# State products placed beside scores and weights; a reordered second norm with the last row in three parts

## What was changed

The state's products of step j-1 are issued at the head of step j, just before its scores, rather than behind the outputs of step j-1; their copies by VectorE stand ahead of the masks and those by ScalarE behind `act_ke`, while odd cores keep the place of `prefix_state`. In the second norm the negated mean is built up in one-column tensor_scalar operations, partly on GpSimd and as soon as each sum is there; the operations from the scale on (`ln2_rows`) are issued one expert pair later. The last chunk's row is normalized and stored in three parts of 768, 512 and 768 columns, the 512 ones stored from ScalarE's queue.

```diff
--- before.py
+++ after.py
@@ -306,6 +306,10 @@
     def gdma(out, in_, sem, waits=()):
         P.wait("gpsimd", waits)
         return P.inc("gpsimd", sem, lambda g: g.dma_start(out=out, in_=in_), 16)
+
+    def sdma(out, in_, sem, waits=()):
+        P.wait("scalar", waits)
+        return P.inc("scalar", sem, lambda g: g.dma_start(out=out, in_=in_), 16)
 
     def ydma(out, in_, sem, waits=()):
         P.wait("sync", waits)
@@ -959,7 +963,11 @@
 
         wi = j - 2 if 0 <= j - 2 < NIT else None
         ai = j if j < NIT else None
+
         toks = []
+        a_st = None
+        if 0 < j <= NIT and c > 0:
+            a_st = state_update(j - 1)
         if ai is not None:
             toks.append(pe_scores(ai))
         if wi is not None:
@@ -967,8 +975,12 @@
         if ai is not None:
             pk = pe_prep(ai)
             act_ke(ai, pk)
+        if a_st:
+            st_s1[j] = state_out_v(j, False, a_st)
         if toks:
             dve_masks(wi, ai, toks)
+        if a_st:
+            state_out_s(j, a_st, st_s1[j])
         if j == NIT:
             dve_ot(j - 3)
         for post in pend_g:
@@ -982,9 +994,7 @@
         b_np = pe_num_den(j) if j < NIT else None
         b_o = pe_outputs(wi) if wi is not None else None
         b_st = None
-        if j < NIT and c + 1 < NM:
-            b_st = state_update(j)
-        elif j < NIT and g + 1 < NG and NPF:
+        if j < NIT and c + 1 == NM and g + 1 < NG and NPF:
             b_st = prefix_state(g + 1)
         b_ct = pe_ct(j - 1) if 0 <= j - 1 < NIT else None
         b_ot = pe_ot(j - 3) if 0 <= j - 3 < NIT else None
@@ -994,7 +1004,7 @@
         if b_np:
             r2 = sm_den(j, b_np)
         if b_st:
-            st_s1[j + 1] = state_out_v(j + 1, c + 1 == NM, b_st)
+            st_s1[j + 1] = state_out_v(j + 1, True, b_st)
         if b_np:
             o3 = sm_max(j, b_np, r2)
         if b_ct:
@@ -1220,21 +1230,34 @@
         ms = [u_bank(c, 2 * h2 + i, bank) for i, bank in enumerate(parts)]
         if split:
             u_part(c, 1, 1024, 512, parts[0][:, :], [ms[0]])
-            ln2_early(c)
+            ln2_second(c)
+            behind.pop(0)()
             u_part(c, 2, 1536, 512, parts[1][:, :], [ms[1]])
         else:
             t = u_part(c, h2, h2 * 1024, 1024, two[:, 0:1024], [ms[1]])
+            if h2 == 0:
+                ln2_first(c)
             for bank in parts:
                 set_free(bank, t)
 
-    early = {}
-
-    def ln2_early(c):
+    firsts = {}
+
+    def ln2_first(c):
 
         u, q = us[c % 3], uq[c % 3]
-        e0 = v_ts1(q.ap(4, 1), q.ap(0, 1), eps_ap, ALU.add, [sums[(c, 0)][1]])
-        s0 = v_tt(u.ap(4, 1), u.ap(0, 1), u.ap(1, 1), ALU.add, [sums[(c, 0)][0], sums[(c, 1)][0]])
-        early[c] = (s0, e0)
+        a0, q0 = sums[(c, 0)]
+        p0 = gop(lambda e: e.tensor_scalar(u.ap(4, 1), u.ap(0, 1), -1.0 / D, nb1.ap(c, 1), ALU.mult, ALU.subtract),
+                 [a0, *ln_tok[c], *s_used.get(c % 3, [])])
+        e0 = gop(lambda e: e.tensor_scalar(q.ap(4, 1), q.ap(0, 1), eps_ap, None, ALU.add),
+                 [q0, *s_used.get(c % 3, [])])
+        firsts[c] = (p0, e0)
+
+    def ln2_second(c):
+
+        u = us[c % 3]
+        p0, e0 = firsts[c]
+        p1 = v_ts(u.ap(4, 1), u.ap(1, 1), -1.0 / D, u.ap(4, 1), ALU.mult, ALU.add, [p0, sums[(c, 1)][0]])
+        firsts[c] = (p1, e0)
 
     def ln2(c, split):
 
@@ -1242,19 +1265,22 @@
         m, u, q = mv[c], us[b], uq[b]
         last_ = 2 if split else 1
         a1, q1 = sums[(c, last_)]
+        p0, e0 = firsts[c]
+        nd = v_ts(u.ap(5, 1), u.ap(last_, 1), -1.0 / D, u.ap(4, 1), ALU.mult, ALU.add, [a1, p0])
         if split:
-            a0, e0 = early[c]
-        else:
-            a0, q0 = sums[(c, 0)]
-            e0 = v_ts1(q.ap(4, 1), q.ap(0, 1), eps_ap, ALU.add, [q0])
-        mu = v_ts(u.ap(5, 1), u.ap(4 if split else 0, 1), u.ap(last_, 1), 1.0 / D, ALU.add, ALU.mult, [a0, a1])
-        d = v_ts1(u.ap(6, 1), u.ap(5, 1), nb1.ap(c, 1), ALU.add, [mu])
-        if split:
-            e0 = v_tt(q.ap(4, 1), q.ap(4, 1), q.ap(1, 1), ALU.add, [e0, sums[(c, 1)][1]])
-        nv = v_stt(q.ap(5, 1), u.ap(6, 1), u.ap(6, 1), q.ap(4, 1), ALU.mult, ALU.subtract, [d, e0])
+            e0 = v_ts1(q.ap(4, 1), q.ap(4, 1), q.ap(1, 1), ALU.add, [e0, sums[(c, 1)][1]])
+        nv = v_ts(q.ap(5, 1), u.ap(5, 1), u.ap(5, 1), q.ap(4, 1), ALU.mult, ALU.subtract, [nd, e0])
         l = s_act(m.ap(2, 1), q.ap(5, 1), AF.Ln, bias=q.ap(last_, 1), scale=-1.0, waits=[nv, q1])
         r = s_act(m.ap(3, 1), m.ap(2, 1), AF.Exp, scale=-0.5, waits=[l])
-        nb = v_stt(u.ap(7, 1), u.ap(5, 1), -1.0, m.ap(3, 1), ALU.mult, ALU.mult, [r])
+        if split:
+            ln2_rows(c, split, nd, l, r)
+        else:
+            behind.append(lambda: ln2_rows(c, split, nd, l, r))
+
+    def ln2_rows(c, split, nd, l, r):
+        b = c % 3
+        m, u = mv[c], us[b]
+        nb = v_ts(u.ap(7, 1), u.ap(5, 1), nb1.ap(c, 1), m.ap(3, 1), ALU.add, ALU.mult, [nd, r])
 
         def norm(eng, lo, n, sem):
             xs = x1[c].ap(lo, n)
@@ -1263,12 +1289,13 @@
             else:
                 o = (vop if eng == "v" else gop)(
                     lambda e: e.tensor_scalar(xs, xs, m.ap(3, 1), u.ap(7, 1), ALU.mult, ALU.add), [nb, r])
-            ydma(yout[c * 128:c * 128 + 128, lo:lo + n], xs, sem, [o])
+            (sdma if eng == "s" else ydma)(yout[c * 128:c * 128 + 128, lo:lo + n], xs, sem, [o])
             return o
 
         if split:
-            norm("v", 0, 1280, "OD0")
-            norm("s", 1280, 768, "OD1")
+            norm("v", 0, 768, "OD0")
+            norm("s", 1536, 512, "OD1")
+            norm("v", 768, 768, "OD0")
         else:
             norm("g", 0, 1024, "OD0")
             s_used[b] = [norm("g", 1024, 1024, "OD1"), l]
@@ -1305,7 +1332,7 @@
     def u_step(npair, split=False):
         _, c, h2 = todo.pop(0)
         u_pair(c, h2, npair, split)
-        if h2 == 0 and behind:
+        if behind:
             behind.pop(0)()
         if h2 == 1:
             behind.append(lambda: ln2(c, split))
```

## What the kernel has to compute

```python
def step_k(hk, x):                      # state of the keys, one token at a time
    hk = hk * g_t[:, :, None, :] + k_t[..., None] * p_t[:, :, None, :]
    return (hk, jnp.einsum('bhk,bhkm->bhm', q_t, hk))
pvT = jax.nn.softmax(okT, axis=-1)
def step_v(hv, x):                      # state of the values
    hv = hv * g_t[..., None] + p_t[..., None] * v_t[:, :, None, :]
    return (hv, jnp.einsum('bhm,bhmv->bhv', pv_t, hv))
...
o = o * jax.lax.rsqrt(jnp.mean(jnp.square(o), axis=-1, keepdims=True) + EPS) * g_norm_weight
o = o * (g * jax.nn.sigmoid(g))
x = _layernorm(x + o.reshape(b, t, VALUE_DIM) @ Wo)

h = jax.nn.relu(jnp.einsum('bsd,de->bse', x, W1) + b1)
alpha = jax.nn.softmax(jnp.einsum('bse,ek->bsk', h, W2) + b2, axis=-1)
vx = jnp.einsum('krd,bsd->bskr', V, x)
uvx = jnp.einsum('kdr,bskr->bskd', U, vx)
x = _layernorm(x + jnp.einsum('bsk,bskd->bsd', alpha, uvx))
```

## Baseline

| | |
|---|---|
| time, median of 3 (lowest to highest) | 875.3 us (875.26 to 875.47) |
| profiled execution, its time / its span | 876.09 us / 874.5 us |
| spans of cores 0, 2, 4, 6 (even) | 873.6, 873.5, 874.5, 873.9 us |
| spans of cores 1, 3, 5, 7 (odd) | 865.1, 862.8, 862.6, 864.5 us |
| busy on core 4: PE, VectorE, ScalarE, GpSimd | 841.7, 363.3, 344.2, 152.0 us |
| core 4 from 95 to 522 us: PE busy, granted clock | 425.12 us of 427.00, 1.00 |

### One profiled run, no edit

How to read it: one execution, slowest core, us unless ns; L and a number is a source line. 1 busy time by engine, 2 the same in 40 slices (tenths; PEclk the granted TensorE clock), 3 DMA queues, 4 the chain that set the end, 5 groups by cost and what they waited for, 6 DMA issues and landing times.

```text
span 874.5 us, 15129 instructions; the slowest of 8 cores (862.6 to 874.5 us)
## 1 busy us (share of the span) xinstructions
PE 841.7 (96%) x5521; PEld 454.6 (52%) x5585; DVE 363.3 (42%) x862; ACT 344.2 (39%) x747; POOL 152.0 (17%) x200
## 2 busy tenths in 40 slices
PE   4999999999999999999999999999999999999992
PEld 1445555555555555555555554444445666655551
DVE  1121355454545455555555555464553000023344
ACT  0221355555556546565555554101122222223344
POOL 7000121222122212222121222002112000001223
PEclk9999999999999999999999999999999999999996
DMA  9999702241322404223340126938803900006225
GB/s 157 194 171 169 120 1 50 49 97 34 64 49 49 96 5 95 50 49 59 88 97 1 63 76 169 271 100 151 139 1 71 216 4 1 1 1 145 97 97 196
DMA packets 14336, 77.45 MB, mean 89 GB/s; under 512 B 1712, under 2 KB 2608, under 8 KB 7344
## 3 DMA queue, kind: packets, MB, share of 16 engines
q0 software_dynamic: 10224, 57.51, 35.9%
q1 hardware_dynamic: 4032, 18.90, 5.6%
HBM read 124.47 MB, written 9.44 MB: 153 GB/s over the span
## 4 chain that ended last, share of the span: by engine, by line
PE 94%; issue 2%; DMA 2%; ACT 1%; DVE 0%; POOL 0%; POOLq 0%; DVEq 0%; ACTq 0%
PE p L254 65%; PE no L254 19%; PE aw L254 4%; PE tb L254 4%; DMA ws_a<-wsp 2%; PE st L254 1%; ACT sqd_a L301 0%; DVE x_a L1204 0%; POOLq L1421 0%; ACT mv_a L298 0%; POOL xfm_a L308 0%; ACT x_a L298 0%; DVE vx_a L274 0%; POOL ws_a L308 0%; DVE us_a L277 0%
## 5 line engine op out<-in xcount | busy, mean ns | idle before, releaser
L254 PE MATMUL p<-s_a,xfm_a 128*128 128x512 bf16 x1117 | 253.0, 379 | 1.8
L254 PEld LDWEIGHTS p<-s_a,xfm_a 128*128 128x128 bf16 x1152 | 111.3, 98 | 123.9
L587 POOL TENSOR_TENSOR ng_a<-ng_a,gt_a 128x512 f32<-128x512 f32 x36 | 45.8, 1273 | 299.6 <-ACT gt_a L298 243.9
L254 PE MATMUL p<-x2fm_a,s_a 128*128 128x384 bf16 x512 | 87.5, 326 | 0.0
L274 DVE TENSOR_TENSOR awm_a<-aw,cbs 128x1024 bf16<-128x1024 f32 (+1 forms) x38 | 44.4, 1168 | 99.6 <-PE aw L254 99.6
L254 PE MATMUL p<-s_a,ofm_a 128*128 128x512 bf16 x325 | 74.6, 379 | 0.6
L254 PE MATMUL p<-xfm_a,wq_a 128*128 128x384 bf16 x384 | 66.2, 326 | 0.0
L254 PEld LDWEIGHTS p<-x2fm_a,s_a 128*128 128x128 bf16 x512 | 48.4, 97 | 32.1 <-issue 0.6
L254 PE MATMUL p<-xfm_a,wk_a 128*128 128x384 bf16 x384 | 64.4, 326 | 0.0
L254 PE MATMUL no<-s_a,ofm_a 128*128 128x512 bf16 x235 | 54.1, 379 | 0.3
L254 PEld LDWEIGHTS p<-s_a,ofm_a 128*128 128x128 bf16 x336 | 32.1, 98 | 36.1
(11 more groups left out here) (157 smaller groups left out, 1100.7 us busy)
## 6 DMA issues: line engine op xcount, KB each, us to landing
s_a<-w1p POOLq DMA_DIRECT2D x10, 1024.0 KB, 14.2
x_a<-x_main SPq DMA_DIRECT2D x9, 1024.0 KB, 12.7
s_a<-wvp POOLq DMA_DIRECT2D x8, 1024.0 KB, 17.0
s_a<-wgp POOLq DMA_DIRECT2D x8, 1024.0 KB, 12.3
s_a<-wop POOLq DMA_DIRECT2D x8, 1024.0 KB, 13.3
y<-x_a SPq DMA_DIRECT2D x16, 512.0 KB, 3.4
wq_a<-wqp POOLq DMA_DIRECT2D x4, 1024.0 KB, 9.5
wk_a<-wkp POOLq DMA_DIRECT2D x4, 1024.0 KB, 9.9
```

Source lines behind the costliest of these rows:

```text
L254: return t.matmul(out, lhsT, rhs, start=start, stop=stop, is_transpose=tp, skip_group_check=skip)
L587: g_tok[it] = gop(lambda e: e.tensor_tensor(b, b, gt.ap(0, 512), ALU.mult), [sg, n])
```

## A guess before measuring

The prediction took TensorE's own time to bound the 32 middle steps and a lagging VectorE the tail. It summed 875.3 - 3.3 (middle) - 3.3 (tail) = 868.7 us, range 866.0 to 872.0.

## Measured

The kernel needs nearly the same time, 0.32% less.

The changed kernel took 872.85 us (median of 7 runs, 871.51 to 873.99) beside 875.42 us for the kernel before: ratio 0.9968, 95% interval 0.9959 to 0.9978, a gain of 2.6 us where 6.6 were forecast.

What follows compares the result with a forecast made beforehand.

Steps and rivals of the forecast that it cites:

- The middle steps: In 32 middle steps TensorE never waits; state products before scores remove one of four shape changes, 0.1 us each: 3.3 us.
- the straight change from one shape to the other: In the middle steps, the forecast counted one switch between state products and scores; its rival said two.
- The rival: Middle steps: late masks and gating stall output products 0.2 us in 32 steps, tiling costs two switches; 878 us, slower 0.05.
- The end: In the tail VectorE lags; moving the operation that waits for ScalarE's scale behind the next part was counted at 3.3 us.
- about 4.5 us by the rows: Tail gain before give-back: 1.22 us waits removed for three rows, and one operation fewer in the last chain.
- should give back one: At the tail, the stores' queue, still busy with the row before, was to take back one of the 4.5 us.

## Looking back

### Why the prediction was wrong

The forecast was 868.7 us, 3.3 us from the middle steps, where the state's products moved beside the scores, and 3.3 us from the reordered second norm at the end; the kernel took 872.85, 2.6 us less than the 875.42 before. The direction was right; the size was more than twice the truth.

**The main cause.** The even cores, which ended last in six of seven executions, finished their work 6.1 to 6.6 us earlier (core 4 had its last row normalized by 862.0 us rather than 868.5), but 2.5 to 4.0 of that went into their last stores: from the last normalizing operation to the end core 4 took 10.0 us, where it had taken 6.0, and the three others 7.7 to 8.4, where they had taken 5.2 to 5.4. Before, the odd cores were done by 862.6 to 865.1 us, and the even ones stored their last row at about 400 GB/s with nobody beside them. The change moved that row into the time in which the odd cores store theirs, and the same busy DMA engines moved 224 to 299 GB/s. With the old step order on the odd cores and their last three rows not stored, the time was 869.97 us (0.9931, 0.9918 to 0.9944), the 6.0 us were back (5.9), and the rate was 390 GB/s; with the same order and all rows stored it was 872.05 us (0.9953, 0.9937 to 0.9970). Without those stores the gain over the kernel before beside it was 6.0 us, nearly the 6.6 forecast.

**The middle steps, 32 changes of array shape at 0.1 us, 3.3 us: right.** At the end of the attention core 4 was 3.3 us ahead, with no new wait in these steps, and the straight change from one shape to the other cost one, not two. Behind the attention a new wait of 0.42 us for VectorE, which the sum did not have, left 3.0 us at the end of the matmuls. The rival, that later masks would stall the output products on these cores, did not come. With the state's move alone the time only fell to 874.72 us (0.9985), 1.2 us less than the kernel before beside it: in two of ten executions an odd core ended last, at 873.4 and 874.0 us, and in the others an even one, which kept only a part of the gain as its last stores took longer.

**The end, "about 4.5 us by the rows", of which the stores' queue "should give back one": this is the step that failed.** The sum was loose to begin with: three waits of 1.22 us and one short operation of about 0.2 us make 3.9, not 4.5, and 4.5 less one is 3.5, not 3.3. Taking the wait for the scale out of VectorE's queue brought 3.1 us with the norm changed alone, and 3.5 in the whole change, not 4.5. A wait of about 0.6 us came in its place (0.63 us on VectorE at 857.49): the first term of the mean is now made on GpSimd, behind 2.4 us of normalizing there. The larger error is the give-back, put at 1.0 us: on core 4 it was 1.2 us with the norm alone and 4.0 with both halves, on the other even cores 2.5 to 3.0 with both. I had thought of the core's own queue and the row before. That is part of it: with the old step order on the odd cores and without the store of that row, the time was 870.63 us (0.9938), 1.4 us less than with it. The other core's stores, which the sum put at nothing, were worth 2.1 us. The norm alone shows the same pair by pair: where the odd neighbour was done storing, the end of the even core took 5.9 and 6.0 us, where it was not, 7.2.

**The odd cores, left out of the sum altogether.** They ended 9 to 12 us ahead of core 4 before, so I took them for free. The change made them later: their matmuls ended at 852.4 to 859.4 us rather than 848.1 to 850.0. On one of them a stall of 1.24 us behind which no semaphore stands, waits for the attention's output of 1.9 us rather than 1.2, and a stretch at the lower clock after them made it 4.3 us later, net of the steps' gain. With the old step order put back there, the time was 872.05 us beside the 872.85 of the whole change, 0.8 us less (1.3 by the ratios), with intervals that overlap (0.9937 to 0.9970, 0.9959 to 0.9978): likely, not settled. The stall does not come from the odd cores' own order: with the old order on the odd cores alone three of four still stopped, for 0.98 to 1.23 us, while with the old order on all cores none did. What makes it stays open. Nor is all lateness the order's: with the old order on all cores and the new norm, the odd cores' matmuls ended at 849.2 to 852.7 us.

**The last row's three parts and ScalarE's queue** make no difference that these runs can show: with two parts from one queue the time was 871.96 us beside 872.05.

That the odd neighbour's stores slow those of the even core is shown; what it is that the two share was not measured by itself. The Trainium skill (HBM Reference, Specifications (TRN2)) says that the two cores of a pair share the bandwidth of their memory, about 358 GB/s each when both stream, and that one alone does better. The traces agree in kind, not in number: about 390 GB/s alone, but 224 to 315 beside the other, below the page's figure; for these stores the measured rates decide.

### What to carry to other kernels

When the end of a kernel is pulled forward, look at what else runs in the time into which it moves: stores that were free because the other cores were done, or not there yet, are priced by what all of them write. An operation that waits for another engine's answer is worth moving behind the next piece of work, but the gain counts only up to the point from which the stores set the pace. Cores that end early are not free when a change touches their order too; read their trace as well as that of the slowest core.

### What the hardware showed

Going straight from products of 64 columns to products of 64 rows costs one change of array shape, about 0.1 us (0.16 us for 0.05 us of columns), like the changes to and from the whole array beside it (0.21 us where 0.12 do without a change, 0.32 where 0.22 do). Two neighbouring cores that store at once moved 224 to 315 GB/s each with their DMA engines busy throughout, where one alone moved 381 to 410. In all four odd cores of the changed kernel, and in none before the change, the run of 128 small state products for the last group stops once for 0.68 to 2.34 us with no semaphore to wait for; the same instructions on the odd cores ran through when the even cores had their old order. A 128x1 `tensor_scalar` on GpSimd took 0.29 to 0.30 us, beside 0.21 to 0.27 on VectorE.
